# Moving the first phase pair of a Fourier attention into the end of the expert stage before it

### Which function is being tuned?

```python
def _L2_ffn_ref(x, Wg, bg, W1, b1, W2, b2):      # 8 experts, the best 2 of each token
    ...
    h = jax.nn.relu(jnp.einsum('nd,edh->enh', xf, W1) + b1[:, None, :])
    y = jnp.einsum('enh,ehd->end', h, W2) + b2[:, None, :]
    out = jnp.einsum('end,ne->nd', y, comb)

def _fourier_kernel(x, proj_mat):
    p = jnp.einsum('blhd,dm->blhm', x, proj_mat) / math.sqrt(D_HEAD)
    return jnp.concatenate([jnp.cos(p), jnp.sin(p)], axis=-1) / math.sqrt(D_KMAP)

def _L3_attn_ref(x, ...):                        # 16 heads of 8, 128 frequencies
    x2 = _layer_norm(x, ln1_g, ln1_b)
    ...
    qp = _fourier_kernel(q, proj_mat)
    kp = _fourier_kernel(k, proj_mat)
    kv = jnp.einsum('blhm,blhd->bhmd', kp, v)
    attn = jnp.einsum('blhm,bhmd->blhd', qp, kv)
    ...
x = x + _L2_ffn_ref(_layernorm(x, axis=-1), ...)
x = x + _L3_attn_ref(_layernorm(x, axis=-1), ...)
```

### What does the change do?

The phases of pair 0 are issued between the second products of the expert stage's last chunk. VectorE does pair 0's rounding, rest and magnitude directly behind its two low parts. A one-element Sin is issued on ScalarE ahead of its last result copy. Pair 0 now lies in S0, the other three buffers move by one, and the first copy of the ring waits for one pair more. The memset of KVT goes from VectorE to GpSimd.

```diff
@@ ffn_pe
                     down(*at_)
                     if f is FFN1 and at_ == (NC - 1, f.blocks - 3):
                         scan_pe(pe, 0)
+                    if f is FFN2 and at_ == (NC - 1, f.blocks - 4):
+                        pe.wait_ge(phase_weights, 1)
+                        pe.wait_ge(act_done, f.block0 + NC * f.blocks)
+                        lin_phases(pe, 0)
@@ ffn_act
             if c == NC - 1:
                 if f is FFN1:
                     scan_act(a, 0)
+                if f is FFN2:
+                    nc.scalar.activation(junk[:, 0:1], zero, ACT.Sin)
                 result(c)
@@ ffn_dve
                 if (c, b) == (NC - 1, f.blocks - 1):
                     for k in (2, 1):
                         low(nc.vector, v, f, block_no(f, c, f.blocks - k))
+                    if f is FFN2:
+                        lin_round_dve(v, 0)
+                        lin_rest(v, 0)
+                        lin_abs(v, 0)
@@ buffers of the pairs
-        RA = [B[:, 4 * k_:4 * k_ + 4, :].rearrange("p a b -> p (a b)") for k_ in range(3)] + [S0[:, :]]
+        RA = [S0[:, :]] + [B[:, 4 * k_:4 * k_ + 4, :].rearrange("p a b -> p (a b)") for k_ in range(3)]
@@ lin_pool
             if cp == 0:
                 body_start(g, 6, 0)
+                nc.gpsimd.memset(KVT[:, :, :, :].rearrange("p s j m -> p (s j m)"), 0.0).then_inc(kvt_cleared, 1)
@@ lin_pe
             if cp == 0:
                 body_start(pe, 6, 0)
-                pe.wait_ge(phase_weights, 1)
-                for p in range(2):
-                    lin_phases(pe, p)
+                lin_phases(pe, 1)
@@ lin_dve
             if cp == 0:
                 body_start(v, 6, 0)
-                nc.vector.memset(KVT[:, :, :, :].rearrange("p s j m -> p (s j m)"), 0.0).then_inc(kvt_cleared, 1)
             for n in range(UP):
                 p = UP * cp + n
-                if not rounds_on_act(p):
+                if not rounds_on_act(p) and p:
                     lin_round_dve(v, p)
-                lin_rest(v, p)
-                lin_abs(v, p)
+                if p:
+                    lin_rest(v, p)
+                    lin_abs(v, p)
@@ ring_act
                 elif k == 0:
-                    a.wait_ge(pair_used, PALL - 3)
+                    a.wait_ge(pair_used, PALL - 2)
```

### What does the profiler show before the change?

How to read it: one execution, slowest core, us unless ns; L and a number is a source line. 1 busy time by engine, 2 the same in 40 slices (tenths; PEclk the granted TensorE clock), 3 DMA queues, 4 the chain that set the end, 5 groups by cost and what they waited for, 6 DMA issues and landing times.

```text
span 875.1 us, 11013 instructions
## 1 busy us (share of the span) xinstructions
PE 718.3 (82%) x3306; PEld 463.8 (53%) x3306; DVE 682.1 (78%) x1609; ACT 568.0 (65%) x924; POOL 399.3 (46%) x435
## 2 busy tenths in 40 slices
PE   4778999689898979999769999977768667667787
PEld 3666776345454667777557777743222222222565
DVE  6666787698999648777768789977888878786784
ACT  5244666476684536665536677766789989788675
POOL 6627565545345105555319977743323334420330
PEclk9889999997998669999979999978899999999999
DMA  4200000001000000000001000000000000000001
GB/s 136 73 12 14 16 15 16 25 24 31 19 25 7 12 1 1 1 1 1 1 0 37 1 1 0 1 0 1 1 0 1 1 1 1 1 0 1 1 0 49
DMA packets 9610, 11.59 MB, mean 13 GB/s; under 512 B 720, under 2 KB 5712, under 8 KB 9552
## 3 DMA queue, kind: packets, MB, share of 16 engines
q1 hardware_dynamic: 9552, 10.89, 4.3%
HBM read 9.84 MB, written 1.05 MB: 12 GB/s over the span
## 4 chain that ended last, share of the span: by engine, by line
PE 37%; DVE 24%; ACT 16%; POOL 12%; issue 10%; DMA 0%; DVEq 0%; ACTq 0%; POOLq 0%
POOL rbuf L1034 3%; PE y_bank L733 3%; PE gate_banks L1265 2%; PE spread_bank L1288 2%; DVE B L1752 2%; PE gate_banks L733 2%; ACT B L1765 2%; DVE B L1247 2%; POOL WL L2175 2%; PE gate_banks L735 2%; PE gate_banks L734 2%; PE y_bank L735 2%; PE y_bank L734 2%; PE up_banks L733 2%; DVE XN L408 2%
## 5 line engine op out<-in xcount | busy, mean ns | idle before, releaser
L1034 POOL TENSOR_TENSOR rbuf<-B,rbuf 128x512 fp32r<-128x512 f32 x96 | 124.3, 1297 | 83.6 <-ACT rbuf L962 83.3
L996 DVE TENSOR_TENSOR B<-B,up_banks 128x512 f32<-128x512 f32 x68 | 46.5, 684 | 42.8 <-PE up_banks L735 26.2
L947 ACT ACTIVATE B<-gate_banks 128x512 f32<-128x512 f32 x68 | 40.5, 598 | 58.8 <-PE gate_banks L735 57.7
L499 POOL TENSOR_SCALAR small<-small 128x4 f32<-128x4 f32 x32 | 8.1, 252 | 145.3 <-DVE small L389 144.6
L962 ACT ACTIVATE rbuf<-B 128x512 fp32r<-128x512 f32 x100 | 62.5, 625 | 14.1 <-DVE B L1012 11.1
L1012 DVE TENSOR_TENSOR B<-B,spread_bank 128x512 f32<-128x512 f32 x96 | 64.7, 680 | 7.1 <-ACT B L951 3.9
L733 PE MATMUL gate_banks<-XH,WH 128*128 128x512 f32 x152 | 66.6, 438 | 0.8 <-ACT YT L1357 0.8
L1762 ACT ACTIVATE B<-B,VEC 128x1024 f32<-128x1024 f32 x48 | 55.4, 1154 | 14.4 <-DVE B L1757 14.4
L735 PE MATMUL gate_banks<-XH,WL 128*128 128x512 f32 x152 | 62.0, 408 | 0.0
L734 PE MATMUL gate_banks<-XL,WH 128*128 128x512 f32 x152 | 61.8, 407 | 0.0
L1247 POOL TENSOR_SCALAR B<-S,WR 128x128 f32<-128x128 f32 x64 | 39.2, 628 | 44.8 <-DVE S L1229 37.8
(11 more groups left out here) (348 smaller groups left out, 2257.2 us busy)
## 6 DMA issues: line engine op xcount, KB each, us to landing
STG<-in_w_split SPq DMA_DIRECT2D x27, 256.0 KB, 2.7
X<-in_x SPq DMA_DIRECT2D x4, 256.0 KB, 4.5
out<-X SPq DMA_DIRECT2D x4, 256.0 KB, 2.3
WR<-in_w_raw SPq DMA_DIRECT2D x1, 524.5 KB, 4.0
STG<-in_w_exact SPq DMA_DIRECT2D x2, 256.0 KB, 2.7
STG<-in_w_split SPq DMA_DIRECT2D x5, 64.0 KB, 1.9
STG<-in_w_split SPq DMA_DIRECT2D x1, 192.0 KB, 2.3
STG<-in_w_split SPq DMA_DIRECT2D x1, 128.0 KB, 2.1
```

What stands on the lines that cost most here:

```text
L1034: e_.tensor_tensor(lo, hidden(f, n), hi.bitcast(F32), ALU.subtract).then_inc(hl_ready, 1)
```

### What were the times without the change?

| what | value |
|---|---|
| median of three runs | 879.71 us |
| profiled execution | 876.92 us |
| its span in the trace | 875.1 us |
| TensorE busy | 718.3 us (82%) |
| VectorE busy | 682.1 us (78%) |
| ScalarE busy | 568.0 us (65%) |
| GpSimd busy | 399.3 us (46%) |
| mean granted TensorE clock | 0.926 of full speed |

### What was expected?

The prediction took VectorE as the engine whose program comes late at the seam between the third expert stage and the Fourier attention. Its sum was 879.7 - 2.9 = 876.8 us, between 873.0 and 880.3.

### Did it help?

The edit hardly moved the run time (-0.46%).

| | before | after |
|---|---|---|
| median | 880.16 us (20 runs, 877.65 to 885.81) | 876.64 us (20 runs, 873.89 to 879.88) |
| ratio of after to before | | 0.9954, 95% interval 0.9937 to 0.9971 |
| profiled execution | 876.92 us | 879.80 us |
| its span in the trace | 875.1 us | 878.0 us |
| VectorE busy | 682.1 us | 680.9 us |

Compared in one session, the change took 0.46% off, about 4.1 us by the ratio and 3.5 us by the medians. The profiled execution of the changed kernel is one of its longest, 2.9 us longer than the profiled one of before. Part of that lies ahead of the change: both kernels run the same code up to the seam, and the one reached it 3.2 us later than the other.

What follows compares the result with a forecast made beforehand.

Steps and rivals of the forecast that it cites:

- VectorE's early start: Seam between third expert stage and Fourier attention: VectorE goes straight on from its low parts, statistics start 2.9 us earlier.
- GpSimd's idleness: At the seam: GpSimd is idle when it takes over the memset of KVT, 0.91 us long on VectorE before.
- The phases in TensorE's gap: Pair 0's two phase products fall into TensorE's 1.01 us wait for GpSimd's low part; second products should keep their times.
- The later wait of the ring: It costs nothing, since ScalarE's output copy in front of it already waits for all pairs.
- The table load: ScalarE's 1.28 us load moves ahead of the result copy into idle time; unmoved, it would now delay the first cosine.
- I take no credit for the clock: Clock behind the seam, granted at 0.74 then 0.64, counted as nothing; TensorE's other gaps could move it a microsecond or two.
- strongest case for a slower kernel: Last second products held up some tenths; lower clock in key chunks gives back all 2.9 us and 1.5 more: 881.2 us.

### Why was the prediction right in time and sign, and where a step missed?

The main cause of the outcome is that VectorE no longer waits at the seam. Before, it stood idle for 2.08 us until the last sum was copied, and cleared a buffer for 0.91 us, ahead of the 3.06 us of pair 0's rounding, rest and magnitude. Times here are counted in each trace from one mark, the end of GpSimd's last low part, the last thing the expert stage makes outside VectorE. Behind it, the next work of VectorE, the LayerNorm statistics, began at 7.56 us before and at 4.87 us after, 2.69 us earlier. The forecast of the whole time was 876.8 us, between 873.0 and 880.3; measured were 876.64 us, with a ratio to the kernel before of 0.9954 (0.9937 to 0.9971). That the two times lie within 0.2 us is luck in part: the forecast took 2.9 us off a start of 879.7, and measured were 3.5 us (4.1 by the ratio) off 880.16.

- VectorE's early start, forecast at 2.9 us, measured 2.69 us. It splits so: with the memset alone moved the statistics came at 7.40 us, with the phases (and the table load and the new order of the buffers) early as well at 6.55 us, and with VectorE's part early too at 4.87 us. The parts are 0.16, 0.85 and 1.68 us. The rounding itself came 3.00 us earlier; 0.06 us went into the rounding (1.22 us instead of 1.16) and 0.25 us into the magnitude. The step that missed here is small: the prediction took GpSimd's idleness as enough for the memset to cost nothing. But it ran from 582.86 to 583.81 us across the start of the magnitude, which took 0.94 us instead of 0.69 us; with the memset on VectorE it took 0.69 us again. The rest, which reads one of its inputs from PSUM, ran beside the same memset for 0.53 us and took 1.22 us as before. The Trainium skill, "SBUF — State Buffer", section "SBUF: two separate sides", states that VectorE and GpSimd share a port pair, that a VectorE instruction in a mode that uses both port pairs contends for it, and that whichever starts first has it for the whole instruction while the other blocks fully. The trace agrees in kind: a magnitude wholly blocked until 583.81 us would have ended at 584.50 us, and it ended at 584.36 us.
- Moving the memset is worth something only together with the rest. Alone it gave 0.16 us, since the phases then ended the wait; put back onto VectorE in the changed kernel it cost 0.83 us.
- The phases in TensorE's gap delayed nothing, as forecast: the copy of the last sum began 2.71 us behind the same mark in both. The 1.01 us that the prediction took for the gap were the weight loads'; the products stood idle for 0.57 us. The two phase products, 0.63 us long, still fitted, since they began 0.17 us before the product ahead of them had ended.
- The later wait of the ring (the last feed-forward stages) cost nothing, as forecast: its first copy began 4.31 us behind the last cosine in both traces.
- The table load, said to be due early since it would now delay the first cosine: without its move the first cosine came 1.4 us later and the second 0.7 us, but the third and the statistics did not, and the whole took 876.29 us with a ratio of 0.9944 (0.9915 to 0.9973), no slower than with it. So the first cosine was delayed as forecast, and no cost in the whole time can be shown; a cost of about 1 us is not excluded. In that trace 3.65 us of lead stood in the later key chunks where the changed kernel had 4.1. The Trainium skill, "ScalarE: Activation LUTs", section "What ACT_TABLE_LOAD costs", puts a switch at 1.283 us for the load and 1.38 us for a drain. The trace agrees on the load (1.28 us) and shows no drain of that size: the rounding ran from 584.08 for 1.11 us, the load from 585.21, and the cosine began at 586.50 us.
- The step that failed outright is "I take no credit for the clock". The prediction allowed a microsecond or two either way and put the term at nothing; it was plus 1.4 us in the key chunks and minus 3.1 us in the query chunks of the traces. From 12 to 24 us behind the mark the clock was granted at 0.67 and 0.61 before and at 1.00 after. The next wait of VectorE for a copy of TensorE's products was 1.32 us long instead of 4.32, some of that was given back, and by the cosine of pair 6 (of the 64 pairs of the attention's keys and queries, counted from 0) 1.4 us stood on top of the 2.7. With only the phases early, and VectorE's part where it was, the same 1.4 us came on top of 1.0 us. With two discarded products in the gap and nothing else changed the clock rose to 0.90 and 0.72, and 0.8 us came on top of nothing, but from pair 14 on they were gone. With only the memset moved, neither came. The Trainium skill, "TensorE: Matmul & The Clock Gate", section "What's actually happening", says that a gate passes full or half rate by how busy the array has lately been; the traces agree in that, with products placed in an idle gap, later ones met another rate.
- The prediction's strongest case for a slower kernel had the last products of the expert stage held up by some tenths, and the clock give back the whole gain in the key chunks. The products kept their times. In the key chunks the clock added to the gain instead, and the giving back came in the query chunks: in both traces of the changed kernel the lead fell from 4.1 us at pair 33 to 1.0 at pair 48, with a clock of 0.89 where it had been 1.00 (120 to 150 us behind the mark).

The lead of the seam lasts where the clock does not fall. Three kernels that differ from the changed one in one part each had a clock of 1.00 in the stretch from 120 to 150 us. At the last cosine the one with VectorE's part put back was 2.4 us ahead of the kernel before, the one with the memset put back 3.4, and the one with the table load put back 3.55; the changed kernel itself was 0.9 us ahead. Counted from the mark to the end of the span they took 297.1, 295.8 and 295.7 us, against 298.9 before: 1.8, 3.1 and 3.2 us less. So the query chunks' falls do not follow from a lead of that size alone.

What stays open is the changed kernel's own whole time. From the mark to the end of the span its two traces are 298.6 us long, a gain of only 0.3 us; the timed runs say 3.5 to 5.7 us by the medians, and 0.46% by the ratio in both sessions. The two traced executions are among the longest of their kernel (879.80 us, second of 20, and 884.72 us, first of 12), with a mean clock of 0.914 and 0.911 where most of the others had 0.916 to 0.924. That the others keep the lead of pair 33, as those three kernels did, would fit the ratio, but none of them was traced, and why the clock falls in these two is not known. How much of the 0.46% is the seam's 2.7 us and how much the clock is thus not settled: the interval of the ratio, 2.6 to 5.5 us, holds 2.7 alone as well as 4.1.

### What carries over to other kernels?

At a seam between stages, look for the engine that is idle only since the stage's start is tied to the last copy, and give it work whose inputs and banks are already free; the gain is the start-to-start distance from the last work to the first shared successor, not the busy time that moves. Hidden work such as a memset becomes visible once the wait in front of it goes, so move it at the same time and look at what runs beside it. Count traces from a common event near the change, and time many runs: single executions here reached the same event up to 8 us apart.

### What did the runs show of the hardware that was not expected?

Two phase products, 0.63 us of TensorE's work in an idle gap and thrown away, changed the granted clock 12 to 18 us behind the end of GpSimd's last low part (the mark) from 0.67 to 0.90, and in that trace the cosines stood 4.7 us behind those of before from pair 48 on. And the pattern of the clock repeated: two executions of the changed kernel came to the mark at 579.41 and 584.35 us, and from there to the last cosine, 226 us later, they agreed to 0.03 us, falls of the clock included. The kernel before and the one with only its memset moved, with marks at 576.18 and 577.86 us, stayed within 0.3 us of each other as far. In other executions it may be otherwise, as the timed runs suggest.
